# Reordering a gated cross-attention and expert feed-forward kernel: four-unit rounds of maxima, paired scores, and a buffer per tile

### Which function is being tuned?

```python
def block(x, ctx, g_xattn, g_ffn, Wq, bq, Wk, bk, Wv, bv, Wo, bo, w1, w3, w2):
    # x (8, 256, 256), ctx (8, 256, 128), 16 heads of 16
    q = layernorm(x) @ Wq + bq
    k, v = ctx @ Wk + bk, ctx @ Wv + bv
    attn = softmax(einsum('bhqd,bhkd->bhqk', q, k) * 0.25)
    x = x + tanh(g_xattn) * (einsum('bhqk,bhkd->bhqd', attn, v) @ Wo + bo)
    t = layernorm(x)              # in 8 groups of 256 tokens, an expert each: (256, 704)
    h = silu(t @ w1[e]) * (t @ w3[e])
    return x + tanh(g_ffn) * (h @ w2[e])
```

### Which lines change?

The same arithmetic is issued in another order. The four q, four k and two v projections all stand ahead of the first scores. Maxima of units 0 to 3, 4 to 7 and 8 to 11 run as three rounds of four, units 12 to 15 stay woven into score groups 2 and 3; groups (0, 1), (4, 5) and (6, 7) are scored in pairs. Score, shift, probability, sigmoid and u tiles get buffers of their own, or banks by a table of tenants. The weights Wk and Wq are loaded in two column halves, with the second x tile between, and the first x tile is normalized, transposed and copied in halves. Some small copies move between VectorE and ScalarE (queries of all but the first half to ScalarE in two activations each, shifts 2 and 3 to VectorE). Gates, ups and downs stand in runs. The steps of the inverse deviation and of the sigmoid become functions of their own. Semaphores are split by tile, and TensorE waits for one value at most once.

```diff
-        shift = sb("shift", [P, 2, PAR, P], BF16)
+        shift = sb("shift", [P, NH, PAR, P], BF16)
...
-        probs = sb("probs", [P, NG, 2, KT, PAR, P])
+        probs = sb("probs", [P, N, 2, KT, PAR, P])
...
-        sT_ps = [psum[:, i:i + 2, :] for i in (0, 2)]
...
+        TENANTS = [
+            [("k", 0, 0), ("q", 0, 0), ("q", 1, 0), ("k", 1, 0), ("sT", 0), ("sT", 2), ("sT", 4), ("sT", 6),
+             ("up", 0)],
+            [("xT_half", 0), ("k", 0, 1), ("v", 0), ("max", 7), ("sT", 0), ("sT", 2), ("sT", 4), ("sT", 6)],
+            [("xT_half", 1), ("xT", 1), ("k", 1, 1), ("q", 1, 1), ("sT", 1), ("shift", 1), ("sT", 3), ("sT", 5),
+             ("sT", 7)],
+            [("q", 0, 1), ("max", 6), ("sT", 1), ("sT", 3), ("sT", 5), ("sT", 7)],
+            [("max", 0), ("max", 4), ("max", 8), ("max", 12), ("uT", 0), ("aT", 0), ("wo", 0), ("x2T", 0),
+             ("gate", 0), ("up", 1), ("hT", 1), ("gate", 3), ("down", 0)],
+            [("max", 1), ("shift", 0), ("max", 9), ("max", 13), ("shift", 2), ("shift", 3), ("uT", 1), ("aT", 1),
+             ("wo", 1), ("hT", 0), ("up", 2), ("hT", 2), ("hT", 3)],
+            [("max", 2), ("v", 1), ("max", 10), ("max", 14), ("gate", 1), ("x2T", 1), ("gate", 2), ("up", 3),
+             ("down", 1)],
+            [("max", 3), ("max", 5), ("max", 11), ("max", 15), ("u", 0), ("u", 1)],
+        ]
+        SCORED = [0, 1, 2, 3, 4, 5, 6, 7, 8, 9, 10, 11, 14, 15, 12, 13]
+        REDUCED = [0, 3, 1, 2, 6, 7, 4, 5, 10, 11, 8, 9, 15, 13, 12, 14]
...
+        sT_at = [[tile in held for held in TENANTS].index(True) for tile in (("sT", n) for n in range(N))]
+        sT_ps = [psum[:, at:at + 2, :] for at in sT_at]
...
+            pool.wait_ge(mask_ready, 1)
+            pool.wait_ge(x_loaded[0], 16)
+            pool.tensor_tensor(bqm[:], bq.unsqueeze(2).to_broadcast([P, DT, PAR]),
+                               mask[:].unsqueeze(1).to_broadcast([P, DT, PAR]), ALU.mult).then_inc(bqm_ready, 1)
...
+            def queries(b, g):
+                act.wait_ge(q_done[b][g], 1)
+                act.wait_ge(bqm_ready, 1)
+                for r in range(PAR):
+                    last = act.activation(qm[:, DT * b + g, r, :], q_ps[b][g], ACT.Identity, bias=bqm[:, g, r:r + 1],
+                                          scale=mask[:, r:r + 1])
...
+            log1(0)
             inv_std1(0)
-            copy_xT(0)
             keys(0, 0)
...
             inv_std1(1)
-            grow_gates()
-            copy_xT(1)
+            copy_second_xT()
+            queries(0, 1)
...
-                if n % 2 and n < NG:
-                    copy_shift((n + 1) // 2)
-                exp(n)
-                if n == NG - 1:
-                    values(1)
-                    copy_u(0)
-                if n == NG + 1:
-                    copy_shift(3)
-                if n == NG + 2:
-                    inv_std2(0)
+            queries(1, 1)
+            values(1)
+            exp(1)
+            exp(0)
+            copy_shift(1)
+            exp(2)
+            exp(3)
+            copy_u(0)
+            exp(4)
+            exp(5)
+            copy_aT(0)
+            exp(6)
+            exp(7)
+            log2(0)
+            inv_std2(0)
             copy_u(1)
-            sigmoid(0)
-            copy_aT(1)
-            sigmoid(1)
-            copy_hT(0)
+            copy_x2T(0)
+            sigmoid_exp(0)
+            sigmoid_ln(0)
+            sigmoid_inverse(0)
+            sigmoid_exp(1)
+            sigmoid_ln(1)
+            sigmoid_inverse(1)
+            log2(1)
             inv_std2(1)
+            copy_last_hT(1)
             copy_hT(1)
-            sigmoid(2)
-            sigmoid(3)
-            copy_hT(2)
+            sigmoid_exp(2)
+            sigmoid_ln(2)
+            sigmoid_inverse(2)
+            sigmoid_exp(3)
+            sigmoid_ln(3)
+            sigmoid_inverse(3)
+            copy_last_hT(3)
             copy_hT(3)
...
+            def norm_half(k):
+                dve.wait_ge(rstd1_done, 1)
+                dve.tensor_scalar(xn[:, 0, k * P:(k + 1) * P], x_sb[0][:, k * P:(k + 1) * P], mv1[:, 0, 0:1],
+                                  rstd1[:, 0:1], ALU.subtract, ALU.mult).then_inc(xn_ready[k], 1)
+            def norm_second():
+                dve.wait_ge(rstd1_done, NB)
+                dve.tensor_scalar(xn[:, 1, :], x_sb[1], mv1[:, 1, 0:1], rstd1[:, 1:2],
+                                  ALU.subtract, ALU.mult).then_inc(xn_ready[2], 1)
+            def first_queries(r):
+                dve.wait_ge(q_done[0][0], 1)
+                dve.scalar_tensor_tensor(out=qm[:, 0, r, :], in0=q_ps[0][0], scalar=bq[:, 0:1],
+                                         in1=mask[:, r:r + 1].to_broadcast([P, P]), op0=ALU.add, op1=ALU.mult)\
+                    .then_inc(qm_ready[0][0], 1)
...
             def two_max(u):
                 half, i = divmod(u, QUAD)
-                dve.wait_ge(max_scores, u + 1)
+                dve.wait_ge(max_scores, SCORED.index(u) + 1)
                 both = negmax[:, half].rearrange("p r i c -> p (r i c)")[:, i * SLOT:P + i * SLOT + PAR:P + 1]
-                dve.tensor_reduce(both, max_ps(u), AX_X, ALU.max, negate=True)\
-                    .then_inc(max_done, 1)
...
             stats1(0)
-            norm1(0)
-            queries(0, 0)
+            invert_gates()
+            join1(0)
+            norm_half(1)
+            norm_half(0)
             stats1(1)
-            queries(0, 1)
+            join1(1)
+            copy_xT_half(0)
+            norm_second()
+            first_queries(0)
+            keys(0, 1)
+            first_queries(1)
             dve.wait_ge(negmax_zero, 1)
-            norm1(1)
             two_max(0)
+            two_max(3)
             two_max(1)
             two_max(2)
-            for u in range(3, 6):
-                two_max(u)
-            queries(1, 0)
-            queries(1, 1)
-            for u in range(6, 10):
-                two_max(u)
-            invert_gates()
-            for u in range(10, 15):
-                two_max(u)
+            two_max(6)
+            two_max(7)
+            keys(1, 0)
+            two_max(4)
+            two_max(5)
+            two_max(10)
+            two_max(11)
+            two_max(8)
+            two_max(9)
+            two_max(15)
+            two_max(13)
+            two_max(12)
+            copy_shift(2)
+            two_max(14)
+            invert(0)
+            copy_shift(3)
             divide(0)
-            two_max(15)
-            copy_aT(0)
             residual(0)
             stats2(0)
+            join2(0)
             norm2(0)
-            copy_x2T(0)
+            invert(1)
             divide(1)
...
+            def need(signal, value=1):
+                if awaited.get(signal.name, 0) < value:
+                    awaited[signal.name] = value
+                    pe.wait_ge(signal, value)
...
+            def maxima(*units):
+                need(max_done, max(REDUCED.index(u) for u in units) + 1)
+            def after_tenant(*tile):
+                for held in TENANTS:
+                    at = held.index(tile) if tile in held else 0
+                    if at > 0:
+                        kind, *n = held[at - 1]
+                        if kind == "max":
+                            maxima(n[0])
+                        elif kind in ("k", "q"):
+                            need((k_ready if kind == "k" else qm_ready)[n[0]][n[1]], PAR if held[at - 1] == ("q", 0, 0) else 1)
+                        elif kind in ("gate", "up"):
+                            need(gated if kind == "gate" else hid_done, n[0] + 1)
+                        elif kind == "hT":
+                            need(hT_ready[n[0]][0])
+                            need(hT_ready[n[0]][1])
+                        else:
+                            released = {"xT_half": xT_ready, "v": v_ready, "shift": shift_ready, "sT": exp_done,
+                                        "u": u_copied, "uT": attn_ready, "aT": aT_ready, "wo": x1_ready,
+                                        "x2T": x2T_ready, "down": fin_done}
+                            need(xT_ready[2] if kind == "xT" else released[kind][n[0]])
             def project_k(b, g):
-                pe.wait_ge((kin_loaded, ctx_loaded)[b], 16)
-                if (b, g) == (1, 0):
-                    pe.wait_ge(max_done, 4)
-                elif (b, g) == (1, 1):
-                    pe.wait_ge(qm_ready, 2)
...
-                    pe.wait_ge(xT_ready, NB)
-                else:
-                    pe.wait_ge(exp_done, 2 * half - 1)
+                need(identb_ready)
+                need(negmax_zero)
+                maxima(*range(QUAD * half, QUAD * (half + 1)))
+                after_tenant("shift", half)
                 for r in range(PAR):
-                    last = pe.matmul(shift_ps[:, r, :], negmax[:, half, r].rearrange("p i c -> p (i c)"), identb[:],
```

(148 more changed lines are left out.)

406 lines of the change are left out of this document (176 added, 230 removed).

### Where does the old version spend its time?

The page is one execution under the profiler, slowest core; times in us unless marked ns, Lnnn a source line. Parts: engine busy times, 40 slices in busy tenths (PEclk is TensorE's granted clock), DMA queues, the critical chain, the costliest instruction groups (busy, mean ns, idle before and its releaser), DMA issues.

```text
span 56.4 us, 1410 instructions; the slowest of 8 cores (55.7 to 56.4 us)
## 1 busy us (share of the span) xinstructions
PE 50.3 (89%) x584; PEld 28.5 (50%) x584; DVE 26.0 (46%) x56; ACT 25.8 (46%) x54; POOL 4.0 (7%) x14
## 2 busy tenths in 40 slices
PE   0999999789889999999999589999999999999910
PEld 0333766487556765768566254345544445443500
DVE  3742037982968586309816230560883004821030
ACT  4412164141742973767632945845730499213000
POOL 4600000200000157000000000000000000000000
PEclk9999999999999999999999999999999999999999
DMA  0592999999999999999999999963000000020002
GB/s 0 122 224 80 278 213 267 337 297 301 324 266 311 370 315 311 355 287 355 326 295 267 258 238 282 224 154 116 17 0 0 12 0 6 6 93 0 0 0 93
DMA packets 4118, 10.44 MB, mean 185 GB/s; under 512 B 464, under 2 KB 1232, under 8 KB 3856
## 3 DMA queue, kind: packets, MB, share of 16 engines
q1 hardware_dynamic: 4112, 10.36, 65.7%
HBM read 10.10 MB, written 0.26 MB: 184 GB/s over the span
## 4 chain that ended last, share of the span: by engine, by line
PE 78%; DMA 7%; ACT 4%; DVE 4%; issue 1%; SPq 1%
PE psum L695 18%; PE psum L727 10%; PE psum L547 10%; DMA kin_sb<-in_early 7%; PE psum L635 6%; PE psum L600 6%; PE psum L501 4%; PE psum L534 4%; PE psum L665 4%; PE psum L591 4%; PE psum L710 3%; PE psum L522 3%; PE psum L646 2%; ACT probs L272 2%; PE psum L567 2%; PE psum L673 1%
## 5 line engine op out<-in xcount | busy, mean ns | idle before, releaser
L374 DVE TENSOR_REDUCE negmax<-psum 128x2 bf16<-128x512 f32 x16 | 10.3, 692 | 5.5 <-PE psum L547 5.5
L695 PE MATMUL psum<-w,x2T 128*32 128x352 f32 x128 | 10.7, 464 | 0.0
L272 ACT ACTIVATE probs<-psum 128x1024 f32<-128x1024 f32 x8 | 8.2, 1020 | 4.6 <-PE psum L600 4.6
L547 PE MATMUL psum<-ks,qm 32*128 32x256 f32 x64 | 8.6, 400 | 0.4 <-DVE negmax L374 0.3
L600 PE MATMUL psum<-qm,ks 32*128 32x256 f32 x64 | 7.4, 379 | 0.0
L547 PEld LDWEIGHTS psum<-ks,qm 32*128 32x128 f32 x64 | 5.4, 184 | 1.2 <-DVE negmax L374 0.7
L695 PEld LDWEIGHTS psum<-w,x2T 128*32 128x32 f32 x128 | 3.5, 109 | 4.3 <-issue 4.2
L635 PE MATMUL psum<-probs,v_sb 128*32 128x128 f32 x128 | 5.2, 279 | 0.6 <-ACT probs L272 0.5
L600 PEld LDWEIGHTS psum<-qm,ks 32*128 32x128 f32 x64 | 5.2, 184 | 0.1
L484 PE MATMUL psum<-ones 128*128 128x512 bf16 x8 | 3.6, 631 | 1.5 <-DVE ones L345 1.5
L635 PEld LDWEIGHTS psum<-probs,v_sb 128*32 128x32 f32 x128 | 3.0, 109 | 2.5 <-ACT probs L272 1.7
(11 more groups left out here) (67 smaller groups left out, 58.5 us busy)
## 6 DMA issues: line engine op xcount, KB each, us to landing
w<-in_w SPq DMA_DIRECT2D x16, 352.0 KB, 10.9
w2a<-in_w2a SPq DMA_DIRECT2D x2, 1024.0 KB, 19.3
w2b<-in_w2b SPq DMA_DIRECT2D x2, 384.0 KB, 20.8
wo_sb<-in_wo SPq DMA_DIRECT2D x1, 384.0 KB, 11.2
kin_sb<-in_early SPq DMA_DIRECT2D x1, 256.0 KB, 3.9
wq<-in_early SPq DMA_DIRECT2D x1, 256.0 KB, 4.8
out<-fin SPq DMA_DIRECT2D x2, 128.0 KB, 1.7
x_sb<-in_early SPq DMA_DIRECT2D x1, 132.0 KB, 2.6
```

Of the source, the lines that this page charges most:

```text
L272: act.activation(probs[:, n % NG].rearrange("p i t r q -> p (i t r q)"), sT_ps[n % 2].rearrange("p i c -> p (i c)"), ACT.Exp, scale=SCALE) ...
L374: dve.tensor_reduce(both, max_ps(u), AX_X, ALU.max, negate=True)\
L547: last = pe.matmul(max_ps(u)[:, r, :], qm[tile_rows(i), half, r, :], ks[tile_rows(i), b, g, :], start=True, stop=True)
L695: last = pe.matmul((gate_ps, up_ps)[t][n][rows, :], x2T[:, b, k, rows], w13[:, c, k, e, t, :], start=(k == 0), stop=(k == DT - 1))
```

### How fast was the old version?

| what | value |
|---|---|
| time, median of 3 runs (lowest, highest) | 58.57 us (58.44, 59.74) |
| the profiled execution's own time | 58.38 us |
| its span, slowest core (all cores) | 56.4 us (55.7 to 56.4) |
| PE / DVE / ACT / POOL busy | 50.3 / 26.0 / 25.8 / 4.0 us |
| granted TensorE clock | 1.0 of full speed on all cores |
| chain that ended last | PE 78%, DMA 7%, ACT 4%, DVE 4% of the span |
| HBM read | 10.10 MB |

### Did it help?

The edit saved 4.1% of the run time.

The changed kernel takes 56.08 us (median of 4 executions, 55.92 to 56.31); the kernel before, run beside it, 59.03 us (58.44 to 59.74). The ratio is 0.9586, with a 95% interval of 0.9551 to 0.9621: 4.1% faster, some 2.4 us. Two of the four executions of the kernel before were slow ones (59.50 and 59.74 us), and the ratio compares the fast ones alone. The profiled execution took 56.06 us, with spans of 53.3 to 54.3 us on the eight cores.

A forecast was written before the change was run, and what follows sets the result against it. TensorE was taken as the bound, holding 78% of the chain that ended last. Gains of 1.0 + 0.3 + 0.5 + 1.0 less 1.3 us of stalls gave 1.5 us, so 57.0 us, with 8 chances in 10 between 55.5 and 58.6 us.

The forecast's parts named there:

- the start: Front of the kernel: smaller first loads and the earlier second x transpose should give about 0.5 us.
- the bubble behind the last pair: TensorE's wait behind the last score pair for a 1.02 us exponential and second norm; tile 0's output projection fills about 1.0 us.
- packing: Score and maxima matmuls: rounds of four units and paired groups take 9.5 us instead of 10.5 us, 1.0 us off the chain.
- longer runs: Gates, ups and downs in longer runs lose a few drains between kinds of matmul, an estimated 0.3 us.
- Waits taken away: Whole chain: ACT and DVE hold only 8%, some 4.5 us, so little waiting is left to remove; no gain counted.
- the new stall at shift 1: Behind pair (0, 1): shift 1's copy queues on ScalarE behind two exponentials while TensorE needs it for group 2; 1.1 us lost.
- The waits around shift 3 and the first division: Further new waits at shift 3 and the first division, put at 0.2 us lost.

### Why was the prediction right in sign and range, and what it mis-sized?

The change gained about 2.4 us, 4.1% (ratio 0.9586, interval 0.9551 to 0.9621), where 1.5 us were forecast. The measured 56.08 us lies within the forecast range of 55.5 to 58.6 us. That the total came this near is in part luck: the terms for the start and for the bubble behind the last pair were too high by 0.9 and 0.6 us, those for packing and for longer runs too low by 0.4 and 1.3 us, and waits worth 1.0 us were not in the sum.

**The main cause.** TensorE runs the same 584 matmuls with 3.3 us less busy time, 50.3 to 47.0 us, because they are better packed onto the row tiles and stand beside others of their kind; two thirds of it is the score and maxima matmuls. It does not come from less waiting in sum: idle time rose from 6.1 to 7.3 us. Between the first maxima and the first gate TensorE's busy time fell by 2.73 us (23.44 to 20.71), by 2.93 us for equal work, and its idle time rose by 0.58 us. By kind of work, read from the timelines of the two kernels:

- 2.0 us is the score groups and maxima, 11.0 to 9.0 us.
- 0.5 us is the q, k and v projections, 4.2 to 3.7 us.
- 0.4 us is the weighings (probabilities times values), 4.7 to 4.3 us, which now stand mostly in runs of 32 and 48 matmuls.

Runs bear out parts of this. With maxima 8 to 11 woven into score groups again and two pairs written as single groups, TensorE was busy 21.66 us instead of 20.71, 0.95 us more. With the projections back in their old places it was busy 21.77 us, 1.06 us more, of which 0.23 us is a transpose that moves with them. The two effects add: with both undone it was busy 22.71 us. For equal work that leaves 1.16 us to the kernel before (23.44 + 0.43 - 22.71, the 0.43 us being another transpose that has moved in). The rows put 0.95 us of this on score groups 4 and 5, which in the kernel before stand apart, with a transpose between them,

```profile
24.30 0.32 PE psum L591 x2
...
25.48 0.59 PE psum L646 x4
26.07 0.32 PE psum L591 x2
26.39 0.86 PE psum L600 x8
```

and take 1.18 + 1.19 us; with both parts undone they still stood one behind the other and took 1.42 us. No run set them apart again, so this share is read and not tested.

**Packing, forecast at 1.0 us: right in kind; its matmuls gave 2.0 us.** The forecast counted the groups and priced each as if it stood alone. By that count the saving is 1.0 us; the rows give 2.0 us. About 0.5 us of the rest is that groups and rounds of the same tiles now stand directly behind each other: the round of maxima behind the first pair added 0.88 us (16.63 to 17.51 us), not 1.15 us, and the shift addition of a group behind another group's scores added 0.10 us, not 0.32 us; this belongs to the next term. The other 0.4 us is score groups 0 and 1, which with their woven maxima kept TensorE busy 2.80 us in the kernel before, 0.44 us above the forecast's price, with a wait for a reduction in their middle.

**Longer runs, forecast at 0.3 us and only in the feed-forward part: the term that was mis-sized.** The feed-forward part gave 0.17 us for equal work. But the same effect in the attention part was not in the sum at all: 0.5 us in the projections, 0.4 us in the weighings, and the 0.5 us among the score groups just named, some 1.4 us. The value projection shows it singly: moved between the weighings, its four matmuls took 1.06 us instead of 0.86, and the two weighings beside it 0.57 us each instead of 1.01 us for both. The Trainium skill, "TensorEngine Tiling (Array Packing)", Key Properties, says that a change of the tiling mode, not of the tile alone, drains TensorE. These rows agree: projections use 128 rows and 128 columns, weighings column tiles of 32, scores row tiles of 32, and a change costs 0.13 us (two times 0.57 less 1.01) to 0.20 us (1.06 less 0.86).

**Waits taken away, put at nothing: 1.0 us.** The forecast held that little waiting was left to remove. Yet three waits of TensorE in the kernel before are gone: 0.5 us for the copy of the second transposed x tile, 0.3 us for a reduction and 0.2 us for the copied keys. With the projections back in their old places the first and the last were there again (0.5 and 0.7 us). They nearly pay for the new stall at shift 1.

**The start, forecast 0.5 us earlier: wrong sign.** The first maxima start at a median of 8.7 us over the cores instead of 8.3 us, 0.4 us later; 0.2 us of it is the second x transpose moved ahead of them. On the slowest core, where they start 0.7 us later, k(0,1) waited 0.5 us for the load of the second weight halves, which landed 5.28 us after its issue. Issuing that load two places earlier did not help, for then the second x tile came late and VectorE held up the first query projection, on the slowest core for 2.0 us.

**The bubble behind the last pair, forecast to shrink by 1.0 us: it shrank by 0.4 us.** The output projection does fill time under an exponential. But the residual and the second norm hang on that projection, so their chain of six small operations, 2.05 us (0.49 + 0.44 + 0.19 + 0.30 + 0.21 + 0.42), begins only behind it, where before part of it ran beside the exponential. From the end of the last pair to the next equal point: 3.07 us before, 2.70 us after without the projection's 1.07 us and the moved transpose's 0.56 us. Only 0.15 us of this is less waiting (TensorE idle 0.80 us before, 0.65 us after); the rest is that three weighings now run as one.

**The new stall at shift 1, forecast at 1.1 us: right.** TensorE waited 0.9 us for the shift's copy and 0.2 us for the exponential ahead of it. The waits around shift 3 and the first division were forecast at 0.2 us; instead TensorE waited 0.4 us for the exponential of group 4, where it had waited 0.5 us for another one before.

**What waits are worth.** Early projections do fill waits: with the second value projection alone moved back, TensorE idled 0.66 us more. But the same move made in the kernel before made its stretch 0.4 us longer (25.59 against 25.19 us), because there the old place of the projection had itself covered an exponential. Filling one wait pays only if the place that the filler leaves is covered by something else; that in the changed kernel it is the weighings held back behind two score groups is an argument, which no run took alone.

### What carries over to other kernels?

Price a reordering by runs, not only by waits: write the sequence of matmul kinds, count the changes between tile shapes, and read the price of a change from two rows of the same matmuls alone and in a run (16 weighings 0.57 us alone, 1.01 us for two such runs in one). Before moving a piece of work into a wait, ask what it was covering where it stood. A bank table and the orders on the other engines belong to one order of matmuls: judge them together, since half of such a change can be worse than none: from the first maxima to the last operation the kernel before took 45.3 us, the changed kernel 42.4 us, and the changed kernel with its packing and its early projections both undone 47.0 us. And look at what an undone piece still keeps: two score groups written singly packed almost as well as a pair (1.43 us against 1.22 us), because nothing stood between them.

### What did the runs show of the hardware that was not expected?

The granted clock fell on single cores of the chip after a thin stretch of TensorE work. With the packing of score and maxima matmuls undone, one core's TensorE was busy 0.25 and 0.28 us in two successive microseconds; on it and three others (mean clock 0.970, spans 56.7 to 57.1 us) the granted clock then was 0.50, that is 1.2 GHz, for some 3.4 us, and cost 1.6 us (26.2 us from the first maxima to the first gate instead of 24.6 us). The other four, with the same order of work, stayed at 1.00 and took 54.4 to 55.4 us, though one of them was busy 0.20 and 0.28 us in the same two microseconds. What decides between the cores is not shown. With the load of the second weight halves moved to third place, a 2.0 us wait of TensorE had the same sequel on core 1: clock 0.50 from 10 to 12 us, and 24.13 us from the first maxima to the first gate instead of 23.05 us. The changed kernel's own stall of 0.9 us left the eight cores at 0.995 to 1.000 in the profiled execution. The Trainium skill, "TensorE: Matmul & The Clock Gate", HAM oscillation, says that idle gaps bring TensorE back to half clock and that such a phase costs half its length; 3.4 us for 1.6 us agrees, though TensorE was not quite idle in the stretch before it. A reordering that only just keeps TensorE fed can so be worth more, or less, than its waits: 1.6 us here beside 0.6 us of waiting.
